# A Mamba-style scan whose state is kept by parity of the head on two halves of the partitions

**Trace summary.** How to read it: one execution, slowest core, us unless ns; L and a number is a source line. 1 busy time by engine, 2 the same in 40 slices (tenths; PEclk the granted TensorE clock), 3 DMA queues, 4 the chain that set the end, 5 groups by cost and what they waited for, 6 DMA issues and landing times. The chain is left out here.

```text
span 513.6 us, 9030 instructions; the slowest of 8 cores (507.7 to 513.6 us)
## 1 busy us (share of the span) xinstructions
PE 449.0 (87%) x3146; PEld 329.1 (64%) x3146; DVE 339.4 (66%) x720; ACT 241.6 (47%) x588; POOL 226.0 (44%) x269
## 2 busy tenths in 40 slices
PE   0868297899899889989798988999999999999996
PEld 0746075676676667666576757866667777677774
DVE  3686745769656788687877767435876666666543
ACT  1228313254823347634477434332545555556653
POOL 5207611149324356644557766313324444544430
PEclk9987758979957999999998979997999999999998
DMA  6900000000000000000000000003211222222100
GB/s 174 334 8 14 1 1 1 0 0 2 1 0 1 2 0 1 0 3 1 1 1 0 3 0 1 1 0 114 63 33 36 68 84 64 80 70 69 33 2 22
DMA packets 8782, 16.54 MB, mean 32 GB/s; under 512 B 2081, under 2 KB 5026, under 8 KB 8482
## 3 DMA queue, kind: packets, MB, share of 16 engines
q1 hardware_dynamic: 7728, 15.93, 9.9%
q10 hardware_dynamic: 1010, 0.03, 0.1%
HBM read 15.70 MB, written 0.26 MB: 31 GB/s over the span
## 5 line engine op out<-in xcount | busy, mean ns | idle before, releaser
L1882 DVE TENSOR_REDUCE part_max<-psum 128x1 f32<-128x512 f32 (+1 forms) x80 | 49.3, 633 | 31.0 <-PE psum L1610 23.3
L1772 ACT ACTIVATE probs<-psum 128x512 f32<-128x512 f32 (+1 forms) x80 | 44.3, 554 | 47.6 <-PE psum L1635 27.4
L1545 POOL TENSOR_TENSOR ex_lo<-ex_raw,ex_hi 128x768 fp32r<-128x768 f32 x22 | 41.1, 1869 | 46.9 <-ACT ex_hi L1744 46.9
L860 DVE SCALAR_TENSOR_TENSOR conv<-psum,conv_w,conv 128x511 f32<-128x511 f32 (+2 forms) x60 | 44.6, 747 | 17.2 <-ACT conv L652 15.8
L502 POOL TENSOR_TENSOR scan<-scan,decay 128x512 f32<-128x512 f32 x16 | 30.5, 1904 | 51.3 <-DVE scan L936 51.3
L104 PE MATMUL psum<-stage 128*128 128x512 f32 (+1 forms) x80 | 38.0, 475 | 13.4 <-DVE conv L860 9.9
L1264 PEld LDWEIGHTS psum<-scan 128*128 128x128 f32 x256 | 36.1, 218 | 8.8 <-issue 8.8
L512 POOL TENSOR_TENSOR yv<-yv,scan 128x512 f32<-128x512 f32 x16 | 20.4, 1273 | 37.0 <-DVE scan L955 36.8
L1264 PE MATMUL psum<-scan 128*128 128x64 f32 x256 | 35.2, 298 | 0.0
L714 ACT ACTIVATE yT_hi<-psum 128x512 fp32r<-128x512 f32 x16 | 9.5, 595 | 54.4 <-PE psum L1275 54.4
L1649 PE MATMUL psum<-probs,values 128*32 128x128 f32 (+3 forms) x768 | 35.0, 256 | 0.0
(11 more groups left out here) (299 smaller groups left out, 1327.9 us busy)
## 6 DMA issues: line engine op xcount, KB each, us to landing
ex_raw<-in_experts SPq DMA_DIRECT2D x22, 384.0 KB, 3.1
x<-in_u SPq DMA_DIRECT2D x4, 512.0 KB, 13.3
zs<-in_factors SPq DMA_DIRECT2D x1, 1024.0 KB, 6.8
xc<-in_factors SPq DMA_DIRECT2D x1, 1024.0 KB, 7.0
xc<-in_w_xbc SPq DMA_DIRECT2D x1, 640.0 KB, 11.2
zs<-in_w_zdt SPq DMA_DIRECT2D x1, 520.0 KB, 8.2
k_parts<-in_w_out SPq DMA_DIRECT2D x1, 512.0 KB, 8.6
k_parts<-in_w_own SPq DMA_DIRECT2D x1, 274.0 KB, 5.3
```

The costliest lines, as they stand in the source:

```text
L860: nc.vector.scalar_tensor_tensor(conv[:, n, back:], bank[:, 0:BLK - back], conv_w[:, n, w:w + 1], conv[:, n, back:], ALU.mult, ALU.add).th ...
L1545: nc.gpsimd.tensor_tensor(w_lo[:, e % WRING, :], w_raw[:, e % RAWS, :], w_hi[:, e % WRING, :].bitcast(F32), ALU.subtract).then_inc(w_lo_re ...
L1772: nc.scalar.activation(probs[:, n % PRING, 0:w], psum[:, B_S + n % 2, 0:w], ACT.Exp, scale=float(DH) ** -0.5).then_inc(prob_ready, 1)
L1882: nc.vector.tensor_reduce(part_max[:, p % 2, sp % SPH, first // BANK:first // BANK + 1], psum[:, MAX_BANKS[u], 0:w], AX, ALU.max).then_inc ...
```

**Starting point.**

| | before |
|---|---|
| time of three runs, median | 520.33 us |
| the profiled execution, its time and its span | 515.28 us, 513.6 us |
| granted TensorE clock, mean over each core's span | 0.924 to 0.942 |
| busy over the span: TensorE, VectorE, ScalarE, GpSimd | 449.0, 339.4, 241.6, 226.0 us |
| 180 to 220 us: TensorE, VectorE busy | 36.47, 30.58 of 40 us |
| 220 to 260 us: TensorE, VectorE busy | 33.97, 32.72 of 40 us |
| 260 to 300 us: TensorE, VectorE busy | 36.96, 30.73 of 40 us |
| wait of TensorE for VectorE's `conv` (L1207), 60 to 330 us | 4.4 us, 4 times |
| wait of TensorE for VectorE's `yv` (L1275), 60 to 330 us | 5.1 us, 5 times |

**Computes.**

```python
Abar = (dtc * A).transpose(0, 3, 1, 2)
Acum = jnp.cumsum(Abar, axis=-1)
Lmat = jnp.where(tri, jnp.exp(seg), 0.0)
xdt = xc * dtc[..., None]
Y_diag = jnp.einsum('bcln,bcsn,bhcls,bcshp->bclhp', Cc, Bc, Lmat, xdt)
decay_states = jnp.exp(Acum[..., -1:] - Acum)
states = jnp.einsum('bcsn,bhcs,bcshp->bchpn', Bc, decay_states, xdt)
...
Y_off = jnp.einsum('bcln,bchpn,bhcl->bclhp', Cc, prev_states, state_decay)
return (Y_diag + Y_off).reshape(b, l, h, p)
```

**Modification.** Even heads of the state go to partitions 0 to 63 and odd heads to partitions 64 to 127, so that the state is 128 rows by 256 columns. The update is two matmuls into the two halves of PSUM's partitions, 256 columns each. C times state is two matmuls with 64 rows each, into the upper halves of two banks, of which the second is shared with C times B; `cT` is written on both halves of the partitions. The decay of the whole chunk is computed per parity (two small matmuls in place of one), and the banks are numbered anew. Two waits are added or moved on TensorE.

```diff
@@ -50,6 +50,7 @@
 DT_STEPS = LOG1P_TERMS + 6
 DT_ROUNDS = DT_STEPS - 1
 SEG_ROWS = 32
+CUM_COLS = 2 * CH * NH + CH * NH // 2
 CUM_ROWS = 3 * CH * NH
 LINE_STEPS = 3
 BROWS = 33
@@ -202,7 +203,9 @@
 STAGE_SIZE = KD * sum(STAGE_COLS)
 LAST_STEP = NC + 3
 PLACES = range(1, 4)
-B_CB, B_XTR, B_SEG, B_YD, B_YO, B_ST, B_RING = 0, 1, 2, 3, 4, 5, 6
+B_XTR, B_SEG, B_YD, B_YO, B_CB, B_ST, B_RING = 0, 1, 2, 3, 4, 5, 6
+HP = NH // 2
+PARITY = [slice(e * NS, (e + 1) * NS) for e in range(2)]
 
 
 def wait(eng, sem, n):
@@ -344,7 +347,7 @@
         cum_high, cum_part = sb("cum_high", [P, P], F32R), sb("cum_part", [P, P])
         cum_rows, seg_line = cum_part, cum_high
         seg_left = sb("seg_left", [P, 2, P], F32R)
-        decay = sb("decay", [P, 2, 3, CH * NH])
+        decay = sb("decay", [P, 2, CUM_COLS])
 
         seg_right = sb("seg_right", [P, NH * P], F32R)
         scan = sb("scan", [P, 2 * NH * P + 4 * DI])
@@ -354,7 +357,7 @@
         cb, btok = sb("cb", [P, P]), sb("btok", [P, NS])
         ss, yvar, yr = sb("ss", [P, NC]), sb("yvar", [P, NC]), sb("yr", [P, NC])
         yT_hi, yT_lo = sb("yT_hi", [P, KI, P], F32R), sb("yT_lo", [P, KI, P], F32R)
-        state, state_d = sb("state", [P, DI]), sb("state_d", [NS, DI])
+        state, state_d = sb("state", [P, DI // 2]), sb("state_d", [P, DI // 2])
 
         rope_parts = s.rope_parts
         pw_raw = rot[:].rearrange("p c h d -> p (c h d)").rearrange("p (k n) -> p k n", k=KD)
@@ -411,6 +414,21 @@
 
         def heads_at(c):
             return slice(c % CH * NH, (c % CH + 1) * NH)
+
+        def decay_in(c):
+            return decay[:, c // CH % 2, 0:CH * NH][:, heads_at(c)]
+
+        def decay_out(c):
+            return decay[:, c // CH % 2, CH * NH:2 * CH * NH][:, heads_at(c)]
+
+        def decay_all(c):
+            return decay[:, c // CH % 2, 2 * CH * NH:][:, c % CH * HP:(c % CH + 1) * HP]
+
+        def pairs(t):
+            return t.rearrange("p (h e d) -> p e h d", e=2, d=HD)
+
+        def off_rows():
+            return psum[:, B_YO:B_YO + 2, BANK // 2:BANK].rearrange("p e (h d) -> p e h d", d=HD)
 
         block = ctx.enter_context(nc.Block())
 
@@ -499,11 +517,11 @@
                 pool.wait_ge(xdt_ready, n + 1)
                 pool.wait_ge(ring_act, taken_by_act("cum", b, 0))
                 wait(pool, state_mm, n)
-                nc.gpsimd.tensor_tensor(heads_of(xw), heads_of(xdt), decay[:, b % 2, 1, heads_at(n)].unsqueeze(2).broadcast_to([P, NH, HD]),
+                nc.gpsimd.tensor_tensor(heads_of(xw), heads_of(xdt), decay_out(n).unsqueeze(2).broadcast_to([P, NH, HD]),
                                         ALU.mult).then_inc(xw_ready, 1)
                 wait(pool, state_ready, n)
-                nc.gpsimd.tensor_tensor(heads_of(state_d[:]), heads_of(state[0:NS, :]),
-                                        decay[0:NS, b % 2, 2, heads_at(n)].unsqueeze(2).broadcast_to([NS, NH, HD]), ALU.mult).then_inc(state_dec, 1)
+                nc.gpsimd.tensor_tensor(state_d[:].rearrange("p (h d) -> p h d", d=HD), state[:].rearrange("p (h d) -> p h d", d=HD),
+                                        decay_all(n).unsqueeze(2).broadcast_to([P, HP, HD]), ALU.mult).then_inc(state_dec, 1)
 
             def gate(c):
                 b, j = c // CH, c % CH
@@ -658,7 +676,7 @@
                     act.wait_ge(seg_in, 16)
                     nc.scalar.activation(cum_high[:], src[:, CUM_ROWS:CUM_ROWS + P], ACT.Copy)
                     nc.scalar.activation(cum_part[:], src[:, CUM_ROWS:CUM_ROWS + P], ACT.Copy, scale=seg_rest)
-                    nc.scalar.activation(decay[:, b % 2].rearrange("p a b -> p (a b)"), src[:, 0:3 * CH * NH], ACT.Exp).then_inc(ring_act, 1)
+                    nc.scalar.activation(decay[:, b % 2, :], src[:, 0:CUM_COLS], ACT.Exp).then_inc(ring_act, 1)
                 elif kind == "qp":
                     nc.scalar.activation(s.pjq[:, n, :], src[:, 0:OWNP], ACT.Copy).then_inc(ring_act, 1)
                 elif kind == "ka":
@@ -684,7 +702,9 @@
                 if n == KI:
                     wait(act, yoff_mm, CH * (b - 1))
                     nc.scalar.activation(bT[0:NS, b % 2, :], conv[0:NS, KI, :], ACT.Silu, bias=conv_b[0:NS, KI:XT]).then_inc(xc_ready, 1)
-                    nc.scalar.activation(cT[0:NS, b % 2, :], conv[NS:P, KI, :], ACT.Silu, bias=conv_b[NS:P, KI:XT]).then_inc(xc_ready, 1)
+                    for rows in PARITY:
+                        i = nc.scalar.activation(cT[rows, b % 2, :], conv[NS:P, KI, :], ACT.Silu, bias=conv_b[NS:P, KI:XT])
+                    i.then_inc(xc_ready, 1)
                 else:
                     wait(act, xtr_mm, CH * (b - 1))
                     nc.scalar.activation(xc[:, b % 2, n, :], conv[:, n, :], ACT.Silu, bias=conv_b[:, n:n + 1]).then_inc(xc_ready, 1)
@@ -948,7 +968,7 @@
                 dve.wait_ge(ring_act, taken_by_act("cum", c // CH, 0))
                 wait(dve, ss_ready, c - 1)
                 y = yv[:, c % 2, :]
-                nc.vector.tensor_tensor(heads_of(y), heads_of(psum[:, B_YO, :]), decay[:, c // CH % 2, 0, heads_at(c)].unsqueeze(2).broadcast_to([P, NH, HD]),
+                nc.vector.tensor_tensor(pairs(y), off_rows(), decay_in(c).rearrange("p (h e) -> p e h", e=2).unsqueeze(3).broadcast_to([P, 2, HP, HD]),
                                         ALU.mult).then_inc(yoff_in, 1)
                 dve.wait_ge(ydiag_mm, c + 1)
                 dve.wait_ge(xd_ready, c + 1)
@@ -957,7 +977,7 @@
             def next_state(c):
                 dve.wait_ge(state_mm, c + 1)
                 dve.wait_ge(state_dec, c + 1)
-                nc.vector.tensor_tensor(state[0:NS, :], psum[0:NS, B_ST, :], state_d[:], ALU.add).then_inc(state_ready, 1)
+                nc.vector.tensor_tensor(state[:], psum[:, B_ST, 0:DI // 2], state_d[:], ALU.add).then_inc(state_ready, 1)
 
             def y_low(c):
                 dve.wait_ge(y_hi, c + 1)
@@ -1196,8 +1216,11 @@
 
                     pe.wait_ge(dA_ready, b + 1)
                     n = CH * NH
-                    for q, m in enumerate((upto[:], after[:], ones[:])):
-                        i = nc.tensor.matmul(bank[:, q * n:(q + 1) * n].rearrange("p (c h) -> p c h", h=NH), m, dA[:, :, 0, :], start=True, stop=True)
+                    for q, m in enumerate((upto[:], after[:])):
+                        nc.tensor.matmul(bank[:, q * n:(q + 1) * n].rearrange("p (c h) -> p c h", h=NH), m, dA[:, :, 0, :], start=True, stop=True)
+                    for e, rows in enumerate(PARITY):
+                        nc.tensor.matmul(bank[rows, 2 * n:CUM_COLS].rearrange("p (c h) -> p c h", h=HP), ones[:, 0:NS],
+                                         dA[:, :, 0, :].rearrange("p c (h e) -> p c h e", e=2)[:, :, :, e], start=True, stop=True)
                     i = nc.tensor.matmul(bank[:, CUM_ROWS:CUM_ROWS + P], dA[:].rearrange("p c r h -> p (c r h)"), upto[:], start=True, stop=True)
                 elif kind == "tr2":
                     pe.wait_ge(xn2_ready, b + 1)
@@ -1243,6 +1266,7 @@
                 b, tok = n // CH, slice(n % CH * P, (n % CH + 1) * P)
                 pe.wait_ge(xc_ready, (XT + 1) * (b + 1))
                 wait(pe, cb_ready, n)
+                wait(pe, yoff_in, n)
                 nc.tensor.matmul(psum[:, B_CB, 0:P], bT[:, b % 2, tok], cT[:, b % 2, tok], start=True, stop=True)
                 nc.tensor.transpose(psum[:, B_CB, P:2 * P], bT[:, b % 2, tok], ident[:]).then_inc(cb_mm, 1)
                 wait(pe, xd_ready, n)
@@ -1255,7 +1279,10 @@
 
                 wait(pe, state_ready, c)
                 wait(pe, y_lo, c - 1)
-                nc.tensor.matmul(psum[:, B_YO, :], cT[:, b % 2, tok], state[:], start=True, stop=True).then_inc(yoff_mm, 1)
+                wait(pe, cb_ready, c + 1)
+                for e, rows in enumerate(PARITY):
+                    i = nc.tensor.matmul(psum[:, B_YO + e, BANK // 2:BANK], cT[rows, b % 2, tok], state[rows, :], start=True, stop=True)
+                i.then_inc(yoff_mm, 1)
                 pe.wait_ge(m_ready, c + 1)
                 pe.wait_ge(xdt_ready, c + 1)
                 wait(pe, own_in, c)
@@ -1264,9 +1291,10 @@
                     i = nc.tensor.matmul(psum[:, B_YD, here], lmat[:, c % 2, h * P:(h + 1) * P], xdt[:, here], start=True, stop=True)
                 i.then_inc(ydiag_mm, 1)
                 pe.wait_ge(xw_ready, c + 1)
-                pe.wait_ge(cb_ready, c + 1)
                 wait(pe, x_done, c - 1)
-                nc.tensor.matmul(psum[0:NS, B_ST, :], btok[:], xw, start=True, stop=True).then_inc(state_mm, 1)
+                for e, rows in enumerate(PARITY):
+                    i = nc.tensor.matmul(psum[rows, B_ST, 0:DI // 2].rearrange("p (h d) -> p h d", d=HD), btok[:], pairs(xw)[:, e], start=True, stop=True)
+                i.then_inc(state_mm, 1)
 
             def y_transposed(c):
                 pe.wait_ge(y_ready, c + 1)
```

**Predicted.** TensorE was taken to bound the sixteen chunks. Overlap saving 7.4 us, less 3.5 us for shape changes and under 1 us for a small matmul, plus a fifth of VectorE's 5 us, made 4 us: 516.3 us, range 509.5 to 521.5.

**After the run.** The edit cost 0.72% of the run time.

The changed kernel takes 521.88 us (median of 13 runs, 520.35 to 525.64) beside 520.8 us (13 runs, 513.0 to 523.64) of the kernel before. The ratio is 1.0072, 95% interval [1.004, 1.0103]: slightly slower. It is taken over executions in which no die lagged behind the other, so it differs a little from the quotient of the two medians. The profiled execution took 521.28 us, its slowest core 519.5 us.

What follows compares the result with a forecast made beforehand.

Steps and rivals of the forecast that it cites:

- TensorE's queue sets the end, so all of its 1.9 us per chunk counts: C times state and the update, over sixteen chunks: 1.9 us a chunk, about 30 us in all, on the end-setting queue.
- The tiles overlap only in part, three lengths of 0.24 us for four: Both changed products: only one pass of each tile overlaps the other, saving 0.23 us per product, 7.4 us in all.
- Switching shape costs about 0.2 us for the row tiles: C times state on TensorE: changing matmul shape costs about 0.2 us for the new row tiles, 3.5 us in all.
- TensorE gains some 3 us; with full overlap 15 us, and a time near 507 us: TensorE's net gain over the chunks: some 3 us; alternative of fully overlapping tiles: 15 us, near 507 us, no chance given.
- VectorE's update falls from 679 to 350 ns: VectorE's state update, 64x512 to 128x256: 679 to about 350 ns, 5 us in all, a fifth or so reaching the end.
- What TensorE gains reaches the end: The scan's chunks: TensorE's gain of some 3 us was counted in the 4 us sum, its queue setting the end.
- The strongest way to the other side: no overlap and dear switches, 526 us: Both tiled products: no overlap at all and 0.4 us per switch, about 526 us; slower by over 1% given 0.09.

**Why the prediction was wrong.**

The prediction was 516.3 us in a range of 509.5 to 521.5, with chances of 0.40 for faster, 0.51 for within 1% and 0.09 for slower. The measured time is 521.88 us, just above the range, and the direction was wrong: 0.7% slower where 0.8% faster was forecast.

- **TensorE's queue sets the end, so all of its 1.9 us per chunk counts.** Right in the durations (C times state 0.94 us, the update 1.00 us per chunk), too strong in the rest: even at equal clock only 6.7 us of the change's savings reached the end (10 us on TensorE, 4 us on VectorE).
- **The tiles overlap only in part, three lengths of 0.24 us for four.** Wrong in size. Issued a second time, the pair of row tiles (C times state in two matmuls of 64 rows) added 0.44 us, two passes' worth, so the tiles overlap wholly. The Trainium skill's "TensorE: Matmul & The Clock Gate", Part 3, puts a pack of tiles at about the duration of one matmul; the 0.44 us agrees. The update fell from 1.00 to 0.58 us as two column tiles; a single product of the same 256 columns took 0.57.
- **Switching shape costs about 0.2 us for the row tiles.** Near: the first set of row tiles took 0.19 us more than the second, and the eight per-head products behind them 1.93 us in place of 1.83. The kernel before paid for narrow shapes as well: between two full products the eight take 1.73. The Trainium skill says in "TensorEngine Tiling (Array Packing)", Key Properties, that changing the tiling mode drains TensorE; the extra 0.19 us fits that, though no row shows the drain itself.
- **TensorE gains some 3 us; with full overlap 15 us, and a time near 507 us.** Mis-sized: the overlap was complete, and at full clock TensorE gained 0.63 us per chunk, 10 us, the rest going to the changes of shape. The time was still not near 507, for the reason below.
- **VectorE's update falls from 679 to 350 ns.** It fell to 417, 4 us in all.
- **What TensorE gains reaches the end.** This is the step that failed. The sum took all durations at the clock of before and put a loss of clock at nothing. With less work per chunk TensorE was granted 1.2 GHz in place of 2.4 for more of the scan: from 60 to 330 us the clock was 0.84 to 0.87 on seven of eight cores, against 0.90 to 0.92, and the mean over the core's span fell from 0.9375 to 0.9152. Within the changed kernel, a straight line through the span and the clock of 80 cores gives 4.2 us lost per 0.01 of clock, so 0.0223 of clock is worth 9.3 us. At equal clock (0.935 on the line of each kernel) the changed kernel's cores would end at 505.5 us against 512.2, 6.7 us sooner. Gain 6.7, loss 9.3: the mean core was 2.7 us later (513.8 against 511.1), the slowest, which sets the time, 3.5 us (520.4 against 516.9).
- **The strongest way to the other side: no overlap and dear switches, 526 us.** The time did end on the other side, by a way that was not named.

The main cause is the lower granted clock that follows from less TensorE work, and it was shown without the change: the kernel before, with half the columns of both products left out, did 13 us less work on TensorE and took 527.52 us, ratio 1.0167 [1.0117, 1.0218], at a clock of 0.8988. At that rate (an estimate: 0.039 of clock for 13 us) the change's 10 us would cost 0.03; it cost 0.0223. In the other direction, with the new layout kept but both products issued as full matmuls, the ratio was 0.9883 [0.9747, 1.002] and the clock 0.9425, with 0.46 us more per chunk on TensorE than in the changed kernel.

What stays open: the clock is no plain function of the work per chunk. With only the update made full again, TensorE had more to do than in the changed kernel, and yet the clock was 0.9113 and the ratio 1.0171 [1.0091, 1.0251]; with only C times state made full it was 0.9273 and 1.0002. Where C times state was in row tiles the clock was 0.012 to 0.016 lower than where it was full, although TensorE had as much to do per chunk: 0.9301 with the row tiles issued twice against 0.9425 with both products full, and 0.9113 against 0.9273 for the two kernels just named. So part of the loss may belong to the shape of the tiles. That it depends on which waits of TensorE grow together is another reading, not shown. Nor was it tried to fill TensorE's waits themselves with useless work.

**What to carry to other kernels.**

When a queue that is busy for nine tenths still waits for another engine now and then, work taken off TensorE may lower its granted clock and lose more than the saving is worth (13 us less work, 1.7% slower here). Price the saving at the clock that the shortened work is granted, and compare spans at equal clock (the cores of one execution spread over 20 us here and give the line). A cheap test ahead of the real change is to leave out about as much of the work as the change would save and to read the clock. A shorter step on the engine that TensorE waits for did no such harm here: with VectorE's state update 4 us shorter in all and both products full, the clock was 0.9425 beside 0.9375 before.

**What the hardware showed that was not expected.**

- 13 us less TensorE work made the kernel 1.7% slower; 7 and 9 to 10 us of useless work added to the changed kernel cost nothing in the mean span (512.8 and 513.6 us against 513.8).
- Float32 matmuls in two row tiles or two column tiles, with both passes of a tile in a row in the program, overlap wholly: 0.44 us for a pair of row tiles that takes 0.87 us as two full matmuls, 0.58 us for the pair of column tiles beside 0.57 for one product of the same width.
- Entering and leaving row tiles costs some 0.2 to 0.3 us together (0.19 in front, 0.10 in the products behind). A neighbour only 64 columns wide costs a full product's run 0.10 us as well, tile or not: eight products took 1.73 us between full ones, 1.83 with one such neighbour, 1.93 with two.
- Cores that run the same instructions in one execution were granted 0.899 to 0.951 and ended 20 us apart (519.5 and 499.2 us). At the same 0.950 the fastest cores of the two kernels ended after 496.7 us (changed) and 502.1 us (before).
